# Decoder block on eight cores: C of the selective scan is spread over the partitions by transfers through device memory instead of by TensorE

### What is the reference?

```python
# x: (4, 512, 128); D_INNER 256, D_STATE 16, DT_RANK 64
x = x + mamba(layernorm(x)) ; x = x + attention(layernorm(x), ctx) ; x = x + moe_ffn(layernorm(x))
# inside mamba, for each token t:
dt, Bm, Cm = split(xc @ W_xproj)            # Cm: 16 numbers for each token
dt = softplus(dt @ W_dt + b_dt)
h = exp(dt_t * A) * h + dt_t * B_t * x_t    # 256 channels x 16 states
y_t = sum(h * C_t[:, None, :], axis=-1)     # each state weighed by C, then summed
```

### What does the change do?

C is taken from one fp32 projection of 16 rows, copied from PSUM by VectorE, written to a table in device memory, and for each pair read back as two rows broadcast to 128 partitions (256 KB) into one of four places, which lie in the space of the first four experts of `w1`. `weigh` multiplies by that tile in SBUF, no longer by a PSUM bank. The last pair is weighed in two operations, one for each state, and the add of its two halves goes. The load of `w1` is cut in three, and two of its parts come when the places are free. `bc_parts`, `spread_c`, the selecting constant and GpSimd's share of the split go; GpSimd no longer waits for weighs that it has nothing to add of; its `picks_q` comes earlier and its `second_steps` one pair later. Three fillers before `turn_u`, three before the first `drive`, and five in pairs (1,4) and (1,5) go. `add_pool_sum` of the second chunk comes a pair later.

```diff
+        c_flat = nc.dram_tensor("c_flat", (NCH, N * CH), FP32, kind="Internal").ap()
+        c_wide = w1[:, 0:C_RING, :].rearrange("p e (n t) -> p e n t", n=2)
...
-        PE_SUMS = {(c, p): (0,) if p < 5 or (c, p) == order[-1] else (0, 1) for c, p in order}
+        POOL_WEIGHS = set()
+        POOL_ADDS = [(0, 0), (0, 1), (0, 2), (0, 3), (0, 4), (1, 0), (1, 1), (1, 2), (1, 3), (1, 4)]
...
+            def flatten_c(c):
+                sp.wait_ge(c_rows_sb.sem, c_rows_sb.at(c))
+                sp.dma_start(c_flat[c, :].rearrange("(n t) -> n t", n=N), c_rows[:, c, :]).then_inc(c_out, 16)
+                sp.wait_ge(c_out, 16 * (c + 1))
+
+            def widen_c(c, p):
+                k = order.index((c, p))
+                if k >= C_RING:
+                    states_read(sp, *order[k - C_RING])
+                sp.dma_start(c_wide[:, k % C_RING, :, :].rearrange("q n t -> q (n t)"),
+                             c_flat[c, 2 * p * CH:2 * (p + 1) * CH].partition_broadcast(P)).then_inc(c_in[k % C_RING], 16)
+
+            flatten_c(0)
+            for p in range(C_RING):
+                widen_c(0, p)
...
-            sp.dma_start(w1[:, :, :], w1_d).then_inc(ffn_in, 16)
+            sp.dma_start(b2r[:, :], b2_d).then_inc(ffn_in, 16)
             sp.dma_start(w2[:, :, :, :], w2_d).then_inc(ffn_in, 16)
+            sp.dma_start(w1[:, C_RING:E, :], w1_d[:, C_RING:E, :]).then_inc(ffn_in, 16)
+            for p in range(C_RING, PAIRS):
+                widen_c(0, p)
+            flatten_c(1)
+            for p in range(PAIRS):
+                widen_c(1, p)
+            states_read(sp, 1, PAIRS - 2)
+            sp.dma_start(w1[:, 0:C_RING - 1, :], w1_d[:, 0:C_RING - 1, :]).then_inc(ffn_in, 16)
...
+            sp.wait_ge(weighed.sem, weighed.at("last"))
+            sp.dma_start(w1[:, C_RING - 1, :], w1_d[:, C_RING - 1, :]).then_inc(ffn_in, 16)
...
-            split_bc1()
...
-                if s == (0, 0):
-                    second_steps()
                 if nxt(*s, SCALE_AHEAD):
                     scale_turned(*nxt(*s, SCALE_AHEAD))
-                add_states(*s)
-                if s == (0, 6):
-                    picks_q()
+                if s in POOL_WEIGHS:
+                    weigh_second(*s)
+                elif s in POOL_ADDS and s[1]:
+                    add_second(*s)
+                if s == (0, 1):
+                    second_steps()
...
             def weigh(c, p):
                 k = order.index((c, p))
-                dve.wait_ge(c_ps.sem, c_ps.at((c, p)))
+                c_landed(dve, c, p)
                 dve.wait_ge(scanned.sem, scanned.at((c, p)))
...
-                weighed.by(nc.vector.tensor_tensor(wy[:, k % W_RING, :, :, :].rearrange("p d n t -> p d (n t)"),
-                                                   hs[:, p, :, :, :].rearrange("p d n t -> p d (n t)"),
-                                                   ps[:, c_bank(c, p), :].unsqueeze(1).to_broadcast([P, DT, 2 * CH]), ALU.mult), (c, p))
+                w, h, wide = wy[:, k % W_RING, :, :, :], hs[:, p, :, :, :], c_wide[:, k % C_RING, :, :]
+                if (c, p) in POOL_WEIGHS or (c, p) == order[-1]:
+                    for n in range(2 if (c, p) == order[-1] else 1):
+                        weighed.by(nc.vector.tensor_tensor(w[:, :, n, :], h[:, :, n, :], wide[:, n, :].unsqueeze(1).to_broadcast([P, DT, CH]), ALU.mult),
+                                   "last" if n else (c, p))
+                else:
+                    both = lambda ap: ap.rearrange("p d n t -> p d (n t)")
+                    weighed.by(nc.vector.tensor_tensor(both(w), both(h), wide.rearrange("p n t -> p (n t)").unsqueeze(1).to_broadcast([P, DT, 2 * CH]), ALU.mult), (c, p))
...
-            bc_parts(0)
+            copy_c_rows(0)
             steps_dt(0)
-            bc_parts(1)
             dve.wait_ge(ut_ps.sem, ut_ps.at(0))
             ut_sb[0].by(nc.vector.tensor_copy(uT[:, 0, :, :].rearrange("p t d -> p (t d)"), ps[:, 7, :]), "ut")
+            copy_c_rows(1)
...
             project_x(1)
-            keep_busy(3, 0)
             turn_u(0)
             project_dt(1)
-            keep_busy(7, 4)
+            keep_busy(4, 4)
             drive(*order[0])
-            spread_c(*order[0])
...
             for s in order:
-                if nxt(*s, 2):
-                    spread_c(*nxt(*s))
...
-                    keep_busy(3, 7)
-                if s == (1, 5):
-                    keep_busy(2, 1)
-                if s[1] == (5 if s[0] else 6):
+                if s[1] == 6:
                     add_pool_sum(s[0])
```

More of the change, by code:

```diff
@@ L45 @@
 ONES = struct.unpack("<f", bytes([0x80, 0x3F, 0x80, 0x3F]))[0]
-DRIVE_RING, DA_RING, W_RING = 2, 3, 3
+DRIVE_RING, DA_RING, W_RING, C_RING = 2, 3, 4, 4
 SCALE_AHEAD = 4
@@ L290, in decoder_kernel @@
         back = lambda c, p, k=1: order[order.index((c, p)) - k] if order.index((c, p)) >= k else None
-        PE_SUMS = {(c, p): (0,) if p < 5 or (c, p) == order[-1] else (0, 1) for c, p in order}
-        POOL_SUMS = {s: tuple(n for n in (1, 0) if n not in PE_SUMS[s] and s != order[-1]) for s in order}
+        POOL_WEIGHS = set()
+        POOL_ADDS = [(0, 0), (0, 1), (0, 2), (0, 3), (0, 4), (1, 0), (1, 1), (1, 2), (1, 3), (1, 4)]
+        last_add = lambda c: [s for s in POOL_ADDS if s[0] == c][-1]
         BY_DVE = {("k1", 0, 0), ("q2", 0, 1), ("q2", 1, 1)}
@@ L300, in decoder_kernel @@
         chunks = range(NCH)
-        consts = sig("consts", ["ident0", "ident", "select0"] + [f"select{j + 1}" for j in range(PARTS)] +
-                     ["mask0", "mask1", "masks", "maskk", "prefer", "sum0", "sum", "down0", "down",
+        consts = sig("consts", ["ident0", "ident", "mask0", "mask1", "masks", "maskk", "prefer", "sum0", "sum", "down0", "down",
                       "k2", "k2_ones", "ctx4", "k", "v1", "v1_one", "v2a", "v2b", "v2a_one"] + [f"v2b_one{c}" for c in range(GH)] +
@@ L320, in decoder_kernel @@
         silu = sig("silu", [("x", 0, 0), ("x", 0, 1), "z", ("x", 1, 0), ("x", 1, 1)])
-        xp_ps = sig("xp_ps", [(0, "dt"), (0, "bc"), (0, "b"), (1, "dt"), (1, "bc"), (1, "b")])
+        xp_ps = sig("xp_ps", [(0, "dt"), (0, "c"), (0, "b"), (1, "dt"), (1, "c"), (1, "b")])
         xp_sb = sig("xp_sb", [(c, "dt") for c in chunks] + [(c, s) for c in chunks for s in ("b0", "b1")])
-        bc_split = sig("bc_split", [(0, s) for s in ("p0", "rest", "p1", "mid", "p2")] + [(1, "p0"), (1, "rest")])
-        bc1_split = sig("bc1_split", ["p1", "mid", "p2"])
+        c_rows_sb = sig("c_rows_sb", chunks)
+        c_out = once("c_out")
+        c_in = [once(f"c_in{k}") for k in range(C_RING)]
         dt_ps = sig("dt_ps", chunks)
@@ L339, in decoder_kernel @@
         scanned = sig("scanned", order)
-        weighed = sig("weighed", order + ["added"])
-        pe_summed = sig("pe_summed", [s for s in order if PE_SUMS[s]])
-        pool_summed = sig("pool_summed", [(c, p, n) for c, p in order for n in POOL_SUMS[c, p] if p])
+        weighed = sig("weighed", order + ["last"])
+        pool_weighed = sig("pool_weighed", [s for s in order if s in POOL_WEIGHS])
+        pe_summed = sig("pe_summed", order)
+        pool_summed = sig("pool_summed", [s for s in POOL_ADDS if s[1]])
         gated = sig("gated", chunks)
@@ L434, in stack, with place_free, c_landed, states_read @@
             queue.dma_start(to[at:at + HD, :, :], parts[s][:, j, :]).then_inc(stack_in[s], 16)
+        def place_free(engine, c, p):
+            if back(c, p, W_RING):
+                engine.wait_ge(pe_summed.sem, pe_summed.at(back(c, p, W_RING)))
+                adds = [s for s in POOL_ADDS if s[1] and (s == back(c, p, W_RING) or back(c, p, W_RING) == (s[0], 0) == (POOL_ADDS[POOL_ADDS.index(s) - 1]))]
+                if adds:
+                    engine.wait_ge(pool_summed.sem, pool_summed.at(adds[-1]))
+        def c_landed(engine, c, p):
+            k = order.index((c, p))
+            engine.wait_ge(c_in[k % C_RING], 16 * (k // C_RING + 1))
+        def states_read(engine, c, p):
+            engine.wait_ge(weighed.sem, weighed.at((c, p)))
+            if (c, p) in POOL_WEIGHS:
+                engine.wait_ge(pool_weighed.sem, pool_weighed.at((c, p)))
         def unit_bank(s, i, u):
@@ L515, in _ @@
                                    base=0, pattern=[[-1, P]], channel_multiplier=1), "ident")
[L516 to L519, removed]
             one(pool.memset(mask_q[:, :], 0.0), "mask0")
@@ L542, in settle @@
             def settle():
-                for signal in (scaled_sb[0], bc1_split, pool_summed, dt1_sb, carry, a_xn[0]):
+                for signal in (scaled_sb[0], pool_weighed, pool_summed, dt1_sb, carry, a_xn[0]):
                     if signal.given:
@@ L615, in add_states, with weigh_second @@
-            def add_states(c, p):
-                pool.wait_ge(weighed.sem, weighed.at((c, p)))
[L617 to L627, removed]
+            def weigh_second(c, p):
+                k = order.index((c, p))
```

(63 more changed lines are left out.)

42 lines of the change are left out of this document (8 added, 34 removed).

### What does the profiler show before the change?

The page is one execution under the profiler, slowest core; times in us unless marked ns, Lnnn a source line. Parts: engine busy times, 40 slices in busy tenths (PEclk is TensorE's granted clock), DMA queues, the critical chain, the costliest instruction groups (busy, mean ns, idle before and its releaser), DMA issues.

```text
span 181.4 us, 4324 instructions; the slowest of 8 cores (180.5 to 181.4 us)
## 1 busy us (share of the span) xinstructions
PE 162.9 (90%) x1613; PEld 117.3 (65%) x1613; DVE 131.7 (73%) x277; ACT 109.9 (61%) x264; POOL 59.3 (33%) x110
## 2 busy tenths in 40 slices
PE   7898998688799796699989889999899999999994
PEld 2445575446445764455567458688586989979894
DVE  2796739999999999993469893798126982566462
ACT  3569699999973596010387758395766557215320
POOL 6497092899647377604077000000000000000000
PEclk9999699999999999999999999999999999999999
DMA  3770699400000000012511000000000000000000
GB/s 78 158 239 3 179 307 278 173 0 0 0 0 0 4 0 0 0 29 51 53 32 27 12 22 4 1 4 5 3 4 0 4 3 4 4 2 16 4 0 14
DMA packets 5402, 7.77 MB, mean 43 GB/s; under 512 B 2443, under 2 KB 4997, under 8 KB 4997
## 3 DMA queue, kind: packets, MB, share of 16 engines
q1 hardware_dynamic: 4973, 7.30, 15.4%
q10 hardware_dynamic: 408, 0.20, 0.5%
HBM read 6.36 MB, written 0.13 MB: 36 GB/s over the span
## 4 chain that ended last, share of the span: by engine, by line
PE 49%; DVE 11%; issue 8%; ACT 6%; POOL 1%; DVEq 0%; POOLq 0%; ACTq 0%
PE ps L1893 8%; PE ps L1908 8%; PE ps L1615 4%; DVE hs L1123 4%; PE ps L1814 4%; DVE wy L1143 3%; PE ps L1790 3%; PE ps L1803 3%; ACT hs L928 2%; PE ps L1840 2%; PE ps L1778 1%; ACT k_stack L903 1%; PE ps L1852 1%; PE ps L1865 1%; PE ps L1820 1%
## 5 line engine op out<-in xcount | busy, mean ns | idle before, releaser
L1123 DVE TENSOR_TENSOR_SCAN hs<-dA,ps 128x1024 f32<-128x1024 f32 x16 | 36.4, 2278 | 2.9 <-PE ps L1582 2.9
L800 ACT ACTIVATE dA<-dts,a_neg 128x255 f32<-128x255 f32 x64 | 27.1, 499 | 1.4 <-DVE hs L1123 0.9
L1615 PE MATMUL ps<-wy,ident 128*128 128x512 f32 x42 | 20.2, 593 | 0.0
L1241 DVE TENSOR_REDUCE nm<-ps 128x1 f32<-128x384 f32 (+1 forms) x32 | 18.0, 616 | 2.7 <-PE ps L1791 2.7
L1143 DVE TENSOR_TENSOR wy<-hs,ps 128x1024 f32<-128x1024 f32 x16 | 19.2, 1205 | 0.0
L1492 PE MATMUL ps<-busy 128*128 128x512 bf16 x62 | 18.0, 410 | 1.2 <-DVE dA L1070 1.2
L602 POOL TENSOR_TENSOR hs<-uT,bt 128x512 f32<-128x512 f32 x16 | 16.5, 1039 | 6.0 <-DVE uT L1209 5.4
L928 ACT ACTIVATE hs<-ps 128x768 f32<-128x768 f32 (+1 forms) x16 | 14.2, 916 | 5.8 <-PE ps L1806 5.8
L1582 PE MATMUL ps<-ident,hs 128*128 128x128 f32 x128 | 16.9, 273 | 0.5 <-POOL hs L602 0.5
L1908 PE MATMUL ps<-w,wy 128*128 128x128 f32 x128 | 16.0, 278 | 0.0
L1893 PE MATMUL ps<-late,w 128*128 128x128 f32 x128 | 15.5, 278 | 0.2 <-ACT late L956 0.2
(11 more groups left out here) (274 smaller groups left out, 338.9 us busy)
## 6 DMA issues: line engine op xcount, KB each, us to landing
w<-in_w SPq DMA_DIRECT2D x2, 2048.0 KB
mats<-in_mats SPq DMA_DIRECT2D x1, 1028.0 KB, 8.5
k_stack<-parts_k SPq DMA_DIRECT2D x6, 64.0 KB
k_stack<-parts_k SPq DMA_DIRECT2D x9, 38.5 KB
x_tok<-in_x SPq DMA_DIRECT2D x2, 128.0 KB, 2.7
w_in<-in_w_in SPq DMA_DIRECT2D x2, 128.0 KB, 3.7
rows<-in_rows SPq DMA_DIRECT2D x1, 196.0 KB, 8.4
k_stack<-parts_k ACTq DMA_DIRECT2D x3, 64.0 KB
```

What stands on the lines that cost most here:

```text
L800: last = nc.scalar.activation(dA[:, order.index((c, p)) % DA_RING, d, n, 1:CH], dts[:, c, d, 1:CH], ACT.Exp, scale=a_neg[:, d, 2 * p + n:2 ...
L1123: scanned.by(nc.vector.tensor_tensor_scan(states, dA[:, k % DA_RING, :, :, :].rearrange("p d n t -> p (d n t)"), driven, 0.0, ALU.mult, AL ...
L1241: s_max.by(nc.vector.tensor_reduce(nm[:, i, h // GH, 0, h % GH:h % GH + 1], ps[:, MAX_BANK[i][h], 0:P * key_tiles(i)].unsqueeze(1), AX.X, ...
L1615: last = mm(two(ps[:, 5, :]), ident[:, :], wy[:, order.index((c, p)) % W_RING, :, n, :], start=(p == 0 and n == 0), stop=(p == PAIRS - 1 a ...
```

### How fast was the old version?

| | before |
|---|---|
| median of 3 runs | 183.43 us (182.96 to 183.55) |
| the profiled execution's own time | 183.22 us |
| span of the profiled execution, slowest core | 181.4 us (cores 180.5 to 181.4) |
| busy in the span: PE / DVE / ACT / POOL | 162.9 / 131.7 / 109.9 / 59.3 us |
| DMA | 7.77 MB, most of it in the first 36 us |
| 16 scans, 16 weighs on DVE | 36.4 us, 19.2 us |

### Did it help?

Slower: a run takes 2.2% more time than it did.

The changed kernel takes 187.8 us (median of 5 runs, 185.76 to 187.85) against 183.32 us (182.96 to 183.55) for the kernel before beside it: ratio 1.0215, 95% interval 1.0183 to 1.0246. The execution that was profiled is the fastest of the five, 185.76 us, span 183.7 us; the other four lie between 187.5 and 187.9 us. Keep that in mind for what follows: this profile explains 2.4 us of the loss, and about 2 us of it are not in it.

A forecast was written before the change was run, and what follows sets the result against it. The prediction took VectorE to bound the scan stage. From 183.4 us it subtracted 1.0 us gained at the scan's start and end and added 3.3 us of contention with GpSimd: 185.7 us, range 182.2 to 188.4 us.

The forecast's parts named there:

- What bounds the scan: Scan stage, first scan to last weigh: VectorE bounds it with 16 scans and 16 weighs, no idle time before the weighs.
- The loss by contention, 3.3 us: Weighs in the scan: two SBUF inputs on VectorE contend with GpSimd, 0.3 us lost in each of 11 pairs.
- The rival, that only GpSimd is held up (182.4 us): Scan: VectorE isn't held up, GpSimd has slack, the 1.0 us gain stays; chance of faster by over 0.3%: 0.30.
- The transfers of C have time: Scan: each 256 KB transfer is issued four pairs, about 13 us, ahead of its use, so transfers have time.
- The gain at the start, 0.8 us: Ahead of the first scan: three fillers and VectorE's split hold u's turning from 20.58 to 21.5 us; 0.8 us gained.
- The gain at the end, 0.2 us: End of the scan: TensorE loses a spread and two fillers, taken as 0.2 us gained.
- TensorE's instructions between the pairs: taking them out gives almost nothing: Scan, between pairs: selecting matmuls and fillers lie on TensorE, off VectorE's path; removing them gives almost nothing.

### Why was the prediction right in its direction and in its main cause, and wrong in its gain?

The main cause of the slowdown is that the weighing of the states by C now reads both its inputs from SBUF and so contends with GpSimd. With that one input put back into PSUM, all else as changed, the kernel took 184.52 us instead of 187.8: 3.3 us. With that one input moved to SBUF in the kernel before, it took 186.92 us instead of 183.37: 3.55 us. Between the two variants of the changed kernel whose number of TensorE instructions was restored, and whose last stores land in time, the one with the input in SBUF takes 186.18 and the one with it in PSUM 183.30: 2.9 us (that pair differs in the start fillers too, which moved the time by nothing elsewhere). So the price is 2.9 to 3.6 us. In the profile the same shows between the first weigh and the gate behind the scan: 53.8 us before, 57.0 after on four cores and 56.1 on the other four.

**What bounds the scan.** The prediction said VectorE, with no slack between scan and weigh. Right: the time that the weighs lost came out at the gate behind the scan, 86.00 instead of 83.83 us, and at the end of the span.

**The loss by contention, 3.3 us.** The mechanism was right, and so was the sum, the latter in part by luck. The prediction took 0.3 us in each of 11 pairs, from a subtraction on GpSimd that it held to have lost 0.4 us; in the changed kernel the same subtraction runs alone and takes 0.67 us instead of 1.03, so that reading was sound. But a weigh that meets no GpSimd operation takes 1.20 us as before, and one that comes second waits for the rest of the other: 1.54, 2.34 and 2.11 us in three pairs, 1.25 to 1.47 in others. Two weighs carry 2.0 of the 3.2 us that the 15 whole ones lost on the profiled core, and four of the eight cores lost only 2.3 us. So the loss hangs on which of the two starts first. With six of GpSimd's adds left out, the weighs fell from 21.3 to 19.2 us and the time to 185.34 us.

**The rival, that only GpSimd is held up (182.4 us).** Wrong: both are. GpSimd's multiply of 512 columns went from 1.27 to 2.14 us where a weigh ran ahead of it, and a weigh from 1.20 to 2.34 us where GpSimd's add ran ahead. The one instance that the prediction rested on, a GpSimd subtraction of 1.03 us beside an add on VectorE, showed only the first side.

**The transfers of C have time.** Right. No weigh of the changed kernel has idle time before it. With all 16 transfers running (11.88 MB moved instead of 7.77), the start fillers in, the second input read from PSUM and the number of TensorE's instructions restored, the kernel takes 183.30 us, ratio 1.0002 to the kernel before.

**The gain at the start, 0.8 us.** The prediction said that three fillers (matmuls on zeros that keep TensorE busy) and VectorE's split of C hold up the turning of u by 0.8 us, and that this comes back. This step failed. It was read from a core on which TensorE ran partly at 1.2 GHz (granted clock 0.60 from 17 to 20 us, 0.83 from 20 to 23). On the six cores of the same execution at full clock the turned u was copied 0.82 us after u was ready, in the changed kernel 0.75: a gain of 0.07 us. What the cores at full clock do gain comes from the other three fillers that went, those before the first `drive`: from the copy to the first scan it is 3.0 us instead of 3.55. With all six fillers put back into the changed kernel the two stretches were 0.75 and 3.62 us. And on single cores the fillers' absence costs more than it gives: one core of the profiled execution has a granted clock of 0.67 from 23 to 26 us and needs 4.6 us for the second stretch. Six of 40 cores in the five profiles without these fillers had such a fall between 23 and 26 us, none of 40 in the five with them. The prediction counted the fillers as time and not what they keep up. The latest core's first weigh came at 29.93 us instead of 30.02, the median core's at 29.0 instead of 29.7. As the time is that of the slowest of eight cores, nothing is left: with the second input from PSUM it was 184.52 us without the fillers and 184.50 with them. Both of these kernels have the late store told of below, which can hide some tenths; the span of their median core, as a mean over the runs, is 180.8 and 181.1 us, and the pair wasn't run free of it.

**The gain at the end, 0.2 us.** Not there. The gate starts 2.59 us after the last weigh in both kernels.

**TensorE's instructions between the pairs: taking them out gives almost nothing.** In the scan this holds: in one execution of the changed kernel the stretch from the first weigh to the gate is 57.0 us alike on a core whose granted clock fell to 0.73 in it and on one that kept 1.00. Putting fillers back between the pairs gave 188.03 us, no faster. For the whole kernel it was wrong, and this term, the largest that was missing, has the other sign. About a hundred TensorE instructions fewer moved a fetch of 16 KB of instructions from between 171 and 175 us to between 177 and about 185 us, where on some cores it meets the last store of the output; that store then lands up to 3.3 us after its issue instead of 1.6, and the kernel can't end before it. Fifty one-column matmuls put into the changed kernel brought 187.8 down to 186.18 us; 45 in the kernel with the second input from PSUM and the start fillers brought 184.50 down to 183.30. So it costs 1.2 to 1.6 us. The transfers of C and the load of `w1` in three parts run in all four of these, so they aren't the cause. Of the changed kernel itself only the fastest execution was profiled, and no core of it has a late store; that the other four, 1.7 to 2.1 us longer, have one is inferred from the second of these pairs of runs, and from five variants whose profiles show it on one to four cores, each with the fetch beside it. Their slowest cores took 185.3 to 186.0 us, while the fastest core of each took 181.7 to 183.3. No core of any profile had a late store without a fetch beside it, and in each of the twelve late stores exactly nine of the 144 packets land apart from the others, after the fetch. The Trainium skill, "Runtime: NRT & Kernel Launch", section "Instruction fetch mechanics", tells of blocks of 16 KiB, 256 instructions each, that the sequencer fetches through a DMA queue of its own; the packets of 16 KB in the records agree, and so does the shift when the count of instructions changes. It calls the cost of crossing a block mostly hidden; here one fetch cost 1.2 to 1.6 us by the store that it delayed, and the measurement decides.

The sum as the runs have it: 183.3 us, plus 2.9 for the contention, plus 1.6 for the late store, plus nothing for the start, is 187.8 us. It closes because its terms are the differences between neighbouring kernels of the series, and the 2.9 includes whatever the start fillers do. The predicted 185.7 us has a loss of the right size, a gain of 1.0 us that isn't there, and lacks the last store.

Left open: why a fetch that occupies a DMA engine for 0.9 to 1.5 us delays the store by 1.0 to 1.7 us, the two not in step, why the fetch comes several microseconds apart on the cores of one execution, and whether another placing of GpSimd's work beside the weighs would take away most of the 2.9 us. None of these was tried.

### What carries over to other kernels?

Before moving an operand of a VectorE instruction from PSUM to SBUF, look at what GpSimd does at that moment: with a second SBUF input the two exclude each other, and where VectorE has no slack each meeting can cost nearly the whole length of GpSimd's operation (1.1 of 1.28 us here). Leaving out instructions that are off the path moves the fetches of the later ones; when a kernel's spans spread over its cores by one or two microseconds, look whether the last store landed late and whether an instruction packet lies beside it, and compare with a run whose number of instructions is padded. Before a gap is read as a gain, look at the granted clock of the core that shows it and at the other seven: here 0.7 of the 0.8 us read off the trace were TensorE at a low clock. And the time of an eight-core kernel is that of its slowest core: a gain that seven cores have is no gain.

### What did the runs show of the hardware?

- VectorE's multiply of 1024 fp32 columns with two SBUF inputs: 1.20 us alone, up to 2.34 us when a GpSimd operation with SBUF inputs had started before it; two GpSimd multiplies of 4 columns: 0.36 us, and 1.34 us when issued during such a weigh. With one input in PSUM neither side changed (1.19 to 1.22 us, and the 0.36 us inside such a multiply).
- One 16 KB packet of instructions at the time of a 64 KB store: the store lands after 2.6 to 3.3 us instead of 1.5 to 1.6, and in all twelve such stores nine of its 144 packets land apart, after the fetch.
- Fifty one-column matmuls between the pairs cost nothing that can be seen: the median core's span is 183.7 us with and without them.
- TensorE's granted clock from 23 to 26 us, cores below full speed: none of 40 in five profiles with six fillers ahead of the first scan, six of 40 in five without. A low clock between 24 and 77 us, where VectorE sets the pace, cost nothing: 57.0 us from the first weigh to the gate with it and without it.
